# Keeping the attention result in SBUF, with a gather ring that grows from nine to thirteen places

## The diff under test

- `rwkv` stays in SBUF (`rw_all`, 32 KB a partition): ScalarE writes the sigmoid there, VectorE multiplies in place, and stage 2's product with Wo reads it. The DRAM copy, its store and its loads are gone.
- The ring of gathered rows has 9 places for the first 80 rows, 11 until row 144 and 13 from then on; the late places lie where token tiles that are finished were. The odd rows' product is written over the gathered row, no longer into a buffer of its own, and there are three buffers for x in stage 2 instead of four.
- The 20 early inner slices are in five groups of 8, 4, 3, 2 and 3 instead of four groups of five. Down units overlap with the last mlp units of a group and the first of the next. Six mlp units run among the transposes ahead of stage 1. The units of a step are placed by their number of matmuls, and so are the pieces of the table.
- ScalarE evicts both halves of a down unit (VectorE did the second).
- The mixes of the next block and the key search run between the units of a step instead of at its end.

```diff
-NSLOT = 13
+RINGS = ((0, 9), (80, 11), (144, 13))
+NSLOT = RINGS[-1][1]
-GP = 5
-NGRP = 4
+GROUPS = (8, 4, 3, 2, 3)
+NGRP = len(GROUPS)
-NGU = 6
+NGU = 5
...
-    d_rw = nc.dram_tensor("rw_scr", [NT, 128, KC * 128], BF16, kind="Internal").ap()
...
     for grp in range(NGRP):
...
+        order += mlps(ic1 - 1, 0, 1) + downs(grp, 0, 4) + mlps(ic1 - 1, 2, 3) + downs(grp, 4, 9)
+        if grp + 1 < NGRP:
+            order += mlps(ic1, 0, 1) + downs(grp, 9, 14) + mlps(ic1, 2) + downs(grp, 14, 16) + mlps(ic1, 3)
+        else:
+            order += downs(grp, 9, 16)
...
     def units(u):
-        return range(9 * u // 2, 9 * (u + 1) // 2)
+        return range(step_at[u], step_at[u + 1])
+
+    def pieces_by(end):
+        if end <= NPRE:
+            return NTAB + 2
+        done = cost[end] - cost[NPRE] + 28 * sum(n <= end for n in step_at[1:])
+        return min(NCH, NTAB + 2 + NCH * done // (cost[NUN] - cost[NPRE] + 28 * NU))
...
     def gpsimd_prog(e):
...
-                if n >= NSLOT:
-                    e.wait_ge(pe_up, n - NSLOT + 1)
+                if slot_last[n] is not None:
+                    e.wait_ge(pe_up, slot_last[n] + 1)
+                elif slot_of[n] >= RINGS[0][1]:
+                    e.wait_ge(pe_wo, 2 if slot_of[n] < RINGS[1][1] else 4)
...
     def tensor_prog(e):
...
         for t in range(NT):
             transposes(t)
             if t == 13:
                 k_unit(0)
+            if t >= 5 and t % 2:
+                b = order[(t - 5) // 2][2]
+                e.wait_ge(ac_xfm, 4 * b + 4)
+                mlp_unit((t - 5) // 2)
...
     def vector_prog(e):
...
         def hidden(n):
             what, i, j = order[n]
+            if what == "down":
+                return
             e.wait_ge(pe_u, n + 1)
-            if what == "down":
-                e.tensor_copy(out=ya[j][:, 512:1024], in_=ps_u[n % 2]).then_inc(dv_h1, 1)
-                return
...
     def scalar_prog(e):
...
             if what == "down":
                 e.wait_ge(pe_g, n + 1)
+                if i == 0:
+                    e.wait_ge(pe_u, n + 1)
                 e.activation(out=ya[j][:, 0:512], in_=ps_g[n % 2], func=AF.Copy)
+                e.wait_ge(pe_u, n + 1)
+                e.activation(out=ya[j][:, 512:1024], in_=ps_u[n % 2], func=AF.Copy).then_inc(ac_sg, 1)
                 return
...
-        def store_rw(u):
-            b, m = u // KC, u % KC
-            if m % 2:
-                e.wait_ge(dv_rwkv, u + 1)
-                e.dma_start(out=d_rw[ts(b, 4), :, ts(m // 2, 256)].rearrange("t p n -> p t n"),
-                            in_=sr[u // 2 % 2].rearrange("p t a n -> p t (a n)")).then_inc(st_rw[u // 2 % 2], 16)
```

More of the change, by code:

```diff
@@ L28 @@
 NTAB = 6
-NSLOT = 13
+RINGS = ((0, 9), (80, 11), (144, 13))
+NSLOT = RINGS[-1][1]
 NG = 32
-GP = 5
-NGRP = 4
-NICA = GP * NGRP
+GROUPS = (8, 4, 3, 2, 3)
+NGRP = len(GROUPS)
+FIRST = [sum(GROUPS[:g]) for g in range(NGRP + 1)]
+NICA = FIRST[-1]
 NICB = NIC - NICA
 NSEG = NICB // 4
-NGU = 6
+NGU = 5
 A_YA = 0
-A_HA = A_YA + NT * 2048
-A_WDA = A_HA + NB * 4 * GP * 256
-A_WK = A_WDA + GP * 2048
+A_RW = A_YA + NT * 2048
+A_WK = A_RW + NT * 2048
 A_WV = A_WK + 16384
@@ L47 @@
 A_XN = A_WQ + 8192
-A_GU = A_XN + KC * XS * 2
-A_ZB = A_GU + NGU * 2048
+A_ZB = A_XN + KC * XS * 2
 A_Z2 = A_ZB + 2 * 2 * 516 * 4
-A_SR = A_Z2 + 2 * 2048
-A_Q = A_SR + 2 * 2048
+A_Q = A_Z2 + 2 * 2048
 A_TK = A_Q + 4096
 A_KEYS = A_TK + 4096
[L55 to L63, removed]
+A_GU = A_KEYS + 2048
+A_X = A_GU + 4 * 2048
+A_END = A_X + 5 * 2048
+H_AT = [None, [A_RW + 24576, A_RW + 28672, A_RW + 16384, A_RW + 20480]]
+H_AT += [[A_RW + 24576, A_RW + 28672, A_X]] * 2 + [[A_X, A_WQ, A_WQ + 4096]]
+W_AT = [[A_X + (1 + c) * 2048 for c in range(4)] + [A_RW + 16384 + c * 2048 for c in range(4)],
+        [A_X + (1 + c) * 2048 for c in range(4)]] + [[A_X + (2 + c) * 2048 for c in range(3)]] * 3
+B_SLOT = [A_MIX + i * 4096 for i in range(6)] + [A_WK + i * 4096 for i in range(3)]
+B_SLOT += [A_YA, A_RW, A_YA + 4096, A_RW + 4096]
+B_GU = [A_XN + i * 8192 for i in range(4)] + [A_WK + 12288 + i * 8192 for i in range(2 * NSEG - 4)]
+B_XT = [A_WK + 28672 + i * 4096 for i in range(3)]
+B_OT = A_WK + 40960
 B_XNL = B_OT + 4096
-B_RWT = B_XNL + 2048
-B_XF = B_RWT + 2 * 2048
-B_HM = B_XF + 2048
+B_XF = B_XNL + 2048
+B_HM = A_WQ
 B_HT = B_HM + NSEG * 1024
 B_DG = B_HT + NSEG * 1024
[L70 to L75, removed]
+B_WO = [A_ZB + c * 2048 for c in range(6)] + [A_Q + c * 2048 for c in range(2)]
+B_WD = [A_GU + c * 2048 for c in range(9)] + [A_Q + (2 + c) * 2048 for c in range(3)]
+assert B_XF + 2048 <= A_MIX and B_DG + 1024 <= A_XN and NICB <= 12
 def ts(i, n=128):
@@ L144, in u32 @@
         return ar_u[:, off // 4:off // 4 + n]
-    xin = [f32(A_YA + i * 4096, 1024) for i in range(4)] + [f32(A_MIX + 8192 + i * 4096, 1024) for i in range(4)]
+    xin = [f32(A_RW + 16384 + i * 4096, 1024) for i in range(4)] + [f32(A_MIX + 8192 + i * 4096, 1024) for i in range(4)]
     x_at = (0, 1, 2, 3, 4, 5, 6, 7, 0, 1, 2, 3, 6, 7, 0, 1)
@@ L178, in build @@
     gslot = [b16(o, 2048) for o in B_SLOT]
-    wd_ic = [b16(B_WD + i * 2048, 1024) for i in range(NICB)]
-    wo_c = [b16(B_WO + i * 2048, 1024) for i in range(KC)]
+    wd_ic = [b16(o, 1024) for o in B_WD]
+    wo_c = [b16(o, 1024) for o in B_WO]
     xnl = b16(B_XNL, 1024)
-    rwt = [b16(B_RWT + i * 2048, 1024) for i in range(2)]
     xf = b16(B_XF, 1024)
@@ L222, in build @@
     ld_gu = [sem("ld_gu%d" % i) for i in range(NGU)]
-    ld_wda = [sem("ld_wda%d" % i) for i in range(GP)]
-    st_rw = [sem("st_rw%d" % i) for i in range(2)]
+    ld_wda = [sem("ld_wda%d" % i) for i in range(8)]
     gath = [sem("gath%d" % i) for i in range(NSLOT)]
@@ L228, in build @@
     ld_wo = sem("ld_wo")
-    ld_rw = [sem("ld_rw%d" % i) for i in range(2)]
-    ld_xt = [sem("ld_xt%d" % i) for i in range(4)]
-    st_out = [sem("st_out%d" % i) for i in range(4)]
+    ld_xt = [sem("ld_xt%d" % i) for i in range(3)]
+    st_out = [sem("st_out%d" % i) for i in range(3)]
     pool_iota = sem("pool_iota")
@@ L255, in n_prod, with mlps, downs @@
         return n // 2
-    order = []
-    for grp in range(NGRP):
-        order += [("mlp", GP * grp + c, b) for c in range(GP) for b in range(NB)]
-        order += [("down", grp, t) for t in range(NT)]
+    order = [("mlp", ic, b) for ic, b in ((0, 0), (1, 0), (0, 1), (1, 1), (0, 2), (0, 3))]
+    NPRE = len(order)
+    def mlps(ic, *bs):
+        return [("mlp", ic, b) for b in bs]
+    def downs(grp, lo, hi):
+        return [("down", grp, t) for t in range(lo, hi)]
+    for grp in range(NGRP):
+        ic0, ic1 = FIRST[grp], FIRST[grp + 1]
+        if grp == 0:
+            order += mlps(1, 2, 3)
+        for ic in range(ic0 + (1 if grp else 2), ic1 - 1):
+            order += mlps(ic, 0, 1, 2, 3)
+        order += mlps(ic1 - 1, 0, 1) + downs(grp, 0, 4) + mlps(ic1 - 1, 2, 3) + downs(grp, 4, 9)
[3 more added lines that the diff above has]
+            order += downs(grp, 9, 16)
@@ L262, in build, with gated, grp_of @@
     at = {x: n for n, x in enumerate(order)}
     NUN = len(order)
-    def h1_part(ic, b):
-        return h_a[b][:, :, ic % GP, :]
-    def units(u):
-        return range(9 * u // 2, 9 * (u + 1) // 2)
+    def gated(n):
+        return sum(what == "mlp" for what, i, j in order[:n])
+    def grp_of(ic):
+        return max(g for g in range(NGRP) if FIRST[g] <= ic)
+    cost = [0]
+    for what, i, j in order:
+        cost.append(cost[-1] + (16 if what == "mlp" else 2 * GROUPS[i] + (i > 0)))
@@ new lines, in build @@
+    step_at = [NPRE]
+    for u0, u1, n1 in ((0, 16, at["down", 1, NT - 1] + 1), (16, 24, at["down", 3, NT - 1] + 1), (24, 32, NUN)):
+        n0 = step_at[-1]
+        for u in range(u0, u1):
+            part = (u + 1 - u0) / (u1 - u0)
+            if u0 == 24:
+                part = min(1.5 * part, 0.75 + (part - 0.5) / 2)
+            goal = cost[n0] + (cost[n1] - cost[n0]) * part
+            step_at.append(min(range(n0, n1 + 1), key=lambda n: abs(cost[n] - goal)))
+    assert step_at[-1] == NUN and all(b - a >= 2 for a, b in zip(step_at, step_at[1:]))
@@ new lines, in units @@
+    def units(u):
+        return range(step_at[u], step_at[u + 1])
[4 more added lines that the diff above has]
+        return min(NCH, NTAB + 2 + NCH * done // (cost[NUN] - cost[NPRE] + 28 * NU))
+    slot_of, slot_turn, slot_last = [], [], []
+    for n in range(NT * NG):
+        n0, k = max(r for r in RINGS if r[0] <= n)
+        if n < n0 + k and n0:
+            older = RINGS[RINGS.index((n0, k)) - 1][1]
+            new = n - n0 < k - older
+            slot_of.append(older + n - n0 if new else (slot_of[n - k]))
+        else:
+            slot_of.append(slot_of[n - k] if n >= k else n)
+        slot_turn.append(slot_of.count(slot_of[-1]))
+        same = [i for i in range(n) if slot_of[i] == slot_of[-1]]
+        slot_last.append(same[-1] if same else None)
@@ new lines, in gu_buf, with h_block @@
+    def gu_buf(c):
```

(165 more changed lines are left out.)

115 lines of the change are left out of this document (47 added, 68 removed).

## The program it belongs to

```python
xn = layernorm(x)                                   # per core: 2048 x 1024
k, v = mix(xn, tmk) @ Wk.T, mix(xn, tmv) @ Wv.T     # mix: this token and the one before
sr   = sigmoid(mix(xn, tmr) @ Wr.T)
s    = (sr * wkv(time_decay, time_first, k, v)) @ Wo.T      # wkv: a scan over the tokens
# product-key experts: 4 heads, the best 8 of 16384 rows each -> 32 rows a token
q    = xn @ Wq.T ; indices, scores = topk_pairs(q, keys)
w    = silu(einsum(xn, down_embed[indices])) * softmax(scores)
experts = einsum(w, up_embed[indices])
mlp  = (silu(xn @ Wg.T) * (xn @ Wu.T)) @ Wd.T       # 4096 inner channels
out  = x + s * silu(mlp + experts)
```

## The kernel as it stood

| what | value |
|---|---|
| profiled execution, time | 1793.8 us |
| its span (slowest core) | 1792.0 us, cores 1772.3 to 1792.0 |
| TensorE / VectorE / ScalarE / GpSimd busy | 75% / 70% / 48% / 46% |
| 200 to 400 us (stage 1) | TensorE 179.46, VectorE 144.61, ScalarE 96.07 us busy; DMA share 1.03, 120 GB/s; granted clock 0.94 |
| 800 to 850 us | TensorE 7.09 us busy; DMA share 1.05, 171 GB/s |
| 900 to 1300 us (stage 2) | TensorE 283.90, VectorE 286.43, ScalarE 198.40 us busy; DMA share 1.00, 317 GB/s; granted clock 0.85 |
| chain that ended last | DMA 57%, issue 16%, TensorE 10%, VectorE 6% |
| ScalarE's evictions of down units | 64, 592 ns each |
| time at which the last table piece has landed | 803.9 us on the chain of waits |

### Profiler output for the unedited kernel

The page is one execution under the profiler, slowest core; times in us unless marked ns, Lnnn a source line. Parts: engine busy times, 40 slices in busy tenths (PEclk is TensorE's granted clock), DMA queues, the critical chain, the costliest instruction groups (busy, mean ns, idle before and its releaser), DMA issues.

```text
span 1792.0 us, 24697 instructions; the slowest of 8 cores (1772.3 to 1792.0 us)
## 1 busy us (share of the span) xinstructions
PE 1346.3 (75%) x5952; PEld 562.6 (31%) x5952; DVE 1255.1 (70%) x2891; ACT 853.4 (48%) x1717; POOL 825.1 (46%) x908
## 2 busy tenths in 40 slices
PE   1699879987999699980546777777777677776767
PEld 1344334432444244330212222222223232322322
DVE  6756785678667866770437777777777777877767
ACT  3634553455444644430325555455555554555545
POOL 3212122222222222224556667667776666676764
PEclk9999989998999999995768989988898898999889
DMA  9999999999999999999999999999999999999996
GB/s 231 178 118 123 124 108 124 124 121 112 124 123 123 114 132 119 115 111 184 260 261 320 325 329 317 325 323 319 321 325 319 319 330 324 316 323 324 319 319 227
DMA packets 147851, 405.62 MB, mean 226 GB/s; under 512 B 15872, under 2 KB 24064, under 8 KB 147712
## 3 DMA queue, kind: packets, MB, share of 16 engines
q0 software_dynamic: 129760, 370.47, 93.6%
q1 hardware_dynamic: 9360, 29.36, 4.9%
q10 hardware_dynamic: 8592, 4.22, 1.2%
HBM read 493.38 MB, written 79.69 MB: 320 GB/s over the span
## 4 chain that ended last, share of the span: by engine, by line
DMA 57%; issue 16%; PE 10%; DVE 6%; POOL 5%; ACT 4%; another core or an unknown queue 1%; DVEq 0%; ACTq 0%; POOLq 0%
DMA tabb<-upE 22%; DMA arena<-tabb,expi 18%; DMA tabb<-downE 17%; ACT arena L1167 3%; PE ps_b L574 3%; DVE arena L976 3%; POOL arena L421 2%; PE ps_a L640 2%; PE ps_b L585 2%; PE ps_d L640 2%; DVE arena L983 1%; DVE arena L927 1%; ACT wfin L1172 1%; POOL arena L388 1%
## 5 line engine op out<-in xcount | busy, mean ns | idle before, releaser
L421 POOL DMA_INDIRECT arena<-tabb,expi x512 | 617.9, 1207 | 304.4 <-issue 143.8
L976 DVE SCALAR_TENSOR_TENSOR arena<-arena 128x1024 bf16<-128x1024 bf16 x256 | 313.0, 1223 | 135.4 <-DMA arena<-tabb,expi 108.2
L1167 ACT ACTIVATE arena<-arena 128x1024 bf16<-128x1024 bf16 x256 | 270.4, 1056 | 234.8 <-DVE arena L983 182.4
L640 PE MATMUL ps_a<-arena 128*128 128x512 bf16 x512 | 169.6, 419 | 194.4 <-DVE arena L927 173.4
L640 PE MATMUL ps_d<-arena 128*128 128x512 bf16 x512 | 169.1, 420 | 116.5 <-DVE arena L927 89.5
L927 DVE TENSOR_SCALAR arena<-c_identb,wfin,probs 128x128 bf16<-128x128 bf16 x512 | 168.6, 329 | 76.1 <-ACT wfin L1172 55.7
L983 DVE TENSOR_TENSOR arena<-arena 128x1024 bf16<-128x1024 bf16 x256 | 175.9, 687 | 47.1 <-DMA arena<-tabb,expi 41.5
L343 POOL DMA_DIRECT2D tabb<-upE x128 | 66.3, 518 | 304.3 <-DMA tabb<-upE 292.6
L343 POOL DMA_DIRECT2D tabb<-downE x128 | 66.3, 518 | 265.4 <-DMA tabb<-downE 252.5
L1172 ACT ACTIVATE wfin<-dots 128x1 f32<-128x1 f32 x512 | 100.8, 202 | 160.9 <-DVE arena L976 91.1
L445 PE MATMUL ps_b<-arena 128*128 128x512 bf16 x640 | 151.8, 379 | 10.6 <-DVE arena L870 9.9
(11 more groups left out here) (130 smaller groups left out, 2054.0 us busy)
## 6 DMA issues: line engine op xcount, KB each, us to landing
tabb<-downE POOLq DMA_DIRECT2D x128, 256.0 KB, 16.3
tabb<-upE POOLq DMA_DIRECT2D x128, 256.0 KB, 16.3
arena<-x_nat SPq DMA_DIRECT2D x32, 512.0 KB, 12.4
arena<-wgS POOLq DMA_DIRECT2D x32, 256.0 KB, 16.3
arena<-wuS POOLq DMA_DIRECT2D x32, 256.0 KB, 17.4
arena<-wdT POOLq DMA_DIRECT2D x32, 256.0 KB, 18.5
arena<-tabb,expi POOLq DMA_INDIRECT x512
out_nat<-arena SPq DMA_DIRECT2D x15, 512.0 KB
```

Source lines behind the costliest of these rows:

```text
L421: e.indirect_dma_start(out=gslot[n % NSLOT], out_offset=None, in_=d_tabb, in_offset=IndirectOffsetOnAxis(ap=expi[:, n:n + 1], axis=0)).the ...
L640: mm = e.matmul(ps_e[w % 2][:, ts(n, 512)], diag[g % 4], gslot[slot][:, 1024 + n * 512:1536 + n * 512], start=(g == 0), stop=(g == NG - 1))
L976: e.scalar_tensor_tensor(out=gslot[slot][:, 0:1024], in0=gslot[slot][:, 0:1024], scalar=1.0, in1=xnl, op0=ALU.mult, op1=ALU.mult, accum_ou ...
L1167: e.activation(out=pdot[q % 2], in_=pdot[q % 2], func=AF.Copy, accum_out=dots[:, g:g + 1]).then_inc(ac_dots, 1)
```

## Measured

Faster: a run takes 1.0% less time than it did.

The kernel after takes 1771.68 us (median of 21 runs, lowest 1763.34), the kernel before beside it 1792.51 us (lowest 1784.39). The ratio is 0.9895, interval 0.9874 to 0.9915: about 19 us less. The ratio leaves out slow executions, more than 1.5% above the fastest and most of them with a lower granted clock on one die, such as the two of 1860 us shown ahead of the prediction.

What follows compares the result with a forecast made beforehand. The prediction took the DMA engines to bound both stages. From the lowest run, 1791 us, it took 20 for the store and 12 for the reload, added 8 for fewer ring places: 1767 us, range 1738 to 1830.

Steps and rivals of the forecast that it cites:

- What bounds the kernel: Both stages: the DMA engines are never short of work and set the time; TensorE about 90% busy beside them in stage 1.
- The store at 20 us: Stage 1: dropping the store of the attention result, 2.8% of the 16 engines over 700 us, saves about 20 us.
- The reload at 12 us: Stage 2: dropping all sixteen 256 KB loads of the attention result saves some 12 us, priced by bytes.
- Nine places at 8 us: Stage 2: fewer ring places let DMA run dry, 5% of 80 rows and 2% of 64, costing some 8 us.
- TensorE "should not end later": Stage 1: six units moved ahead against 32 more identity matmuls, so TensorE should end no later; no time charged.
- ScalarE's added evictions at nothing: Stage 1: 96 more evictions of 0.59 us, 57 us, on a half idle ScalarE; counted as nothing.
- The strongest way to the other side: Stage 1: ScalarE, behind VectorE's scan, evicts late; TensorE takes 60 us longer, casts follow, 1830 us; chance of slower 0.10.

## Review

### Why the prediction was right, and where its terms were off

The main cause of the 19 us is the DMA traffic of the attention result, 4 MB stored and 4 MB loaded again per core, which is gone. With that traffic put back into the new kernel the gain is gone too and the time is 0.6% above the old kernel (ratio 1.0063, interval 1.0036 to 1.0090), where the new kernel has 0.9895. So the traffic is worth about 28 us in the new kernel, and everything else in the change costs about 11 us where the traffic is there. Where it is gone, no cost of the rest can be told: the old kernel without the traffic has a ratio of 0.9879 (0.9738 to 1.0021), and on one chip the old and the new order of stage 1, both without it, issue their first gather at 827.9 and 828.2 us. The two parts do not simply add up, as the prediction's sum took them to.

- **What bounds the kernel: right but for the end of stage 1.** The prediction held that the 16 DMA engines set the end of both stages. After the change their share is still 1.01 in stage 1 and 0.99 in stage 2, and the stages got shorter as bytes went. But at the end of stage 1 GpSimd now waits 7.6 to 11.7 us on every core for TensorE's last r unit, after its last cast is issued; before, it did so on none.
- **The store at 20 us: too large.** Its packets took 2.8% of 700 us, and the prediction took that time as the time that would come free. Two kernels that differ by the store alone issue their last table piece at 796.2 and 809.0 us: 13 us. Packet time is not displaced time: without the store the casts' queue had 2.4 points more of the time (98.5% to 100.9%), but moved only 1.1 MB more where 3.9 MB went.
- **The reload at 12 us: about right.** From the first gather to the end, old kernels without it took 940 us; the old kernel took 953.5 us, in a trace not taken beside them. The few times taken on one chip make it 8 us.
- **Nine places at 8 us: too large.** (The prediction's own shares, 5% of 80 rows and 2% of 64 at 1.7 us, add up to 9.) With nine places to the end stage 2 got 12 us longer over 432 rows, 1.6% a row instead of the predicted 5%. That makes some 2 us for 80 rows; the 64 rows with eleven places were not measured by themselves.
- **TensorE "should not end later": wrong.** The prediction counted six units moved ahead and 32 more identity matmuls. TensorE ended stage 1 at 816.2 instead of 807.6 us, in traces not taken side by side, and its last k, v or r unit, which the first gather waits for, at 812.8 instead of 791.2 us (medians of eight cores). The count missed two things. The six units are 96 matmuls, but at 90 us TensorE was only some 45 ahead of the old kernel (253 against 208 in the records), little more than the 32 it had to add. And the units were put in another order, with the last k, v or r unit 3 instead of 16 us ahead of TensorE's end. From 90 us on TensorE's waits went from 75 to 80 us in all: on core 2 those for weights from none to 22.6 us and those for ScalarE from 24.4 to 37.5, while those for VectorE fell from 50.6 to 19.9. The largest of each, first before, then after:

```profile
PE ps_b L519 <- DVE arena L867: 30.9, 9, 4.6
```

```profile
PE ps_c L496 <- DMA arena<-wuS: 19.2, 4, 6.9
PE ps_b L570 <- ACT arena L1115: 16.2, 5, 5.5
PE ps_b L570 <- DVE arena L935: 10.7, 2, 7.7
```

The casts ended 15 us sooner, but the first gather went out only 10 us sooner, for the wait on TensorE's last r unit: 5 of the 15 us were lost there. Which part of the change makes the 11 us that the rest costs beside the traffic was not tried.
- **ScalarE's added evictions at nothing, and as the danger: the wrong engine.** The strongest way to the other side was told as ScalarE evicting late, TensorE ending late, the casts starving, and 1830 us. The mechanism exists, but VectorE sets it off. With the second half evicted by VectorE again the ratio is 0.9971 (0.9950 to 0.9993): TensorE's last k, v or r unit ended at 836.1 us and held the first gather until 841.4 us. The casts starved as well, since GpSimd stood up to 21.7 us in front of them and the DMA share fell to 0.36 over 20 us, but they were issued by 801.5 us and did not set the end. In this order of units the move to ScalarE is needed for about 14 of the 19 us.

That the forecast of 1767 us lay close to 1771.68 is in part luck. The traffic was put at 32 us, where the new kernel shows 28. Against it stood 8 us for places, of which some 2 were paid, and nothing for the reordering, so that the charge for places stood in for a cost that the prediction did not see.

### What to carry to other kernels

Where the DMA engines are busy throughout, look for transfers that can vanish before looking at engines; but price them by two kernels that differ by the transfer, since packet time can promise too much (19 us of packets here, 13 us sooner without them). A queue that issues both the bulk transfers and loads that wait for another engine ties the two together: with pieces that land in 15.4 us and six in flight, a wait of 9.7 us in that queue let the DMA share fall to 0.61 for 5 us and one of 21.7 us let it fall to nothing. So before reordering, look at the longest wait in that queue, count the waits of each engine beside its work, and list what the first transfer of the next stage waits for: here one unit that ended 22 us later took back a third of the 15 us that the casts had gained.

### What the runs showed of the hardware

A DMA share of 1.01 to 1.03 does not tell how much is moved. In the casting stage of the two kernels that differ by the store, the queues of casts and store added up to 101.1% and the casts alone to 100.9% (medians of eight cores), at 119 and 115 GB/s in all; the casts gained only 1.1 of the 3.9 MB that went.

The six units ahead of stage 1 came with a lower granted clock: in 45 to 90 us it was 0.80, a mean over its two levels, with TensorE 30.46 us busy, after 14.93 us of work in the first 45 us. Before it was 0.96 with 27.77 us busy, after 7.46 us of work. No run separates the cause.
